# Products without a reader between TensorE's last products: a fused stack of four graph layers

## The diff under test

In the slots b >= NB, behind each turn of the state and each product rel, z and y, TensorE runs four fp16 products of a 128x128 block of `v_hi` with 512 columns of it. They write bank `p_r`, which nobody reads any more. Ahead of them TensorE waits until the last reader of `p_r` among the gates is done. With the slots of the last batch, that is behind two of the four turns, and behind all four z, y and rel: 14 places, 56 products.

```diff
+WARM = 4
...
+            spare = v_hi[:, :, :, :].rearrange("p l k c -> p (l k c)")
+
+            def keep_busy(b):
+
+                if b >= NB:
+                    ge(pe, r_ready, S * NB)
+                    for _ in range(WARM):
+                        pe.matmul(p_r[:, :], spare[:, 0:P], spare[:, 0:W], start=True, stop=True)
...
                     turn(p_b, lambda c: h_st[:, g, P * c:P * c + P], C).then_inc(hT_ps, 1)
                     read_by("b", v2_done, G * q + g + 1)
+                    keep_busy(b)
...
                     last.then_inc(rel_ps, 1)
                     read_by("a", rel_ready, G * q + g + 1)
+                    keep_busy(b)
...
                     last.then_inc(z_ps, 1)
                     read_by("b", zT_ready, G * q + g + 1)
+                    keep_busy(b)
...
                     last.then_inc(y_ps, 1)
                     read_by("a", v3_done, G * q + g + 1)
+                    keep_busy(b)
```

## The computation

```python
x = LN(x + L0(x, adj))        # log map, adj @ x_tan, exp map, projection
x = LN(x + L1(x, adj, mask))  # five steps of a gated recurrent unit over (adj != 0)
x = LN(x + L2(x, adj))        # D^-1/2 adj D^-1/2 @ (x @ W.T + b), adj without its diagonal in D
x = LN(x + L3(x, adj))        # h = LN(x)*gamma + beta; x + relu((adj @ h) @ W_rel + b_rel + h @ W_root)
```

## The kernel as it stood

| what | value |
|---|---|
| median of 3 runs | 1060.96 us |
| profiled execution, its time | 1059.56 us |
| profiled execution, its span | 1057.8 us |
| TensorE busy, whole span | 963.2 us (91%) |
| last gate product ends | about 1004.2 us |
| first product z (L1096) begins, half the columns per us of full speed | 1011.15 us |
| first product y (L1125) ends | 1017.36 us |
| last product y begins, ends | 1024.35, 1026.41 us |
| first rel (L1087) begins, ends | 1029.47, 1031.56 us |
| second rel ends | 1038.02 us |
| last convolution ends, span ends | 1049.24, 1057.8 us |

### Profiler output for the unedited kernel

One profiled execution on the slowest core, in us unless ns is written; L12 is line 12 of the kernel. 1 busy time (PEld: TensorE's weight loads), 2 busy tenths in 40 slices (PEclk: granted clock), 3 DMA queues, 4 the chain that ended last, 5 costly groups with the idle time before them and its releaser, 6 DMA issues.

```text
span 1057.8 us, 20798 instructions
## 1 busy us (share of the span) xinstructions
PE 963.2 (91%) x6252; PEld 604.3 (57%) x6252; DVE 858.2 (81%) x2742; ACT 877.5 (83%) x1994; POOL 787.0 (74%) x1070
## 2 busy tenths in 40 slices
PE   5498989999999989999899999999899998999955
PEld 3344645675556645576556755566455754666455
DVE  4657698888987898978988889878989789868665
ACT  7687989878998789788998789987898889976643
POOL 4755888778795897868886897958978688865472
PEclk9699999999999999999999999999999999999978
DMA  5244352324623454324523335234533332233201
GB/s 122 43 110 108 79 123 51 81 69 102 121 45 87 90 114 87 81 56 105 128 44 81 88 84 119 55 77 97 123 71 82 71 90 51 51 83 98 60 1 41
DMA packets 233534, 86.43 MB, mean 82 GB/s; under 512 B 173904, under 2 KB 225232, under 8 KB 233424
## 3 DMA queue, kind: packets, MB, share of 16 engines
q1 hardware_dynamic: 231968, 84.38, 35.8%
q10 hardware_dynamic: 1456, 0.72, 0.3%
HBM read 17.90 MB, written 8.39 MB: 25 GB/s over the span
## 4 chain that ended last, share of the span: by engine, by line
PE 39%; DVE 22%; POOL 19%; ACT 9%; issue 9%; DMA 1%; DVEq 0%; POOLq 0%; SPq 0%; ACTq 0%
POOL hs_st L577 5%; POOL d_s L495 5%; DVE h_st L845 3%; DVE p_z L841 3%; DVE res L901 3%; PE p_b L1065 3%; PE p_b L1066 3%; PE p_agg L1029 3%; PE p_a L1087 3%; DVE st L778 3%; POOL deg_pre L583 3%; PE p_n L1011 3%; POOL ball L565 2%; PE p_r L1015 2%; PE p_r L1012 2%
## 5 line engine op out<-in xcount | busy, mean ns | idle before, releaser
L577 POOL TENSOR_TENSOR hs_st<-h_st,hs_st 128x512 f16<-128x512 f32 x128 | 149.4, 1168 | 162.8 <-ACT hs_st L684 162.8
L831 DVE SCALAR_TENSOR_TENSOR p_n<-p_n,bias_hn,r_s 128x512 f32<-128x512 f32 x160 | 120.9, 756 | 119.4 <-ACT r_s L631 119.3
L495 POOL TENSOR_TENSOR d_s<-h_st,c_s 128x512 f32<-128x512 f32 x128 | 162.7, 1271 | 31.1 <-ACT c_s L704 31.0
L631 ACT ACTIVATE r_s<-p_r,bias_rz,down 128x512 f32<-128x512 f32 x160 | 125.0, 781 | 6.4 <-PE p_r L1015 6.3
L679 ACT ACTIVATE p_z<-p_z,bias_rz,down 128x512 f32<-128x512 f32 x160 | 119.8, 749 | 10.3 <-PE p_z L1015 9.0
L704 ACT ACTIVATE c_s<-p_n,bi,down 128x512 f32<-128x512 f32 x160 | 124.0, 775 | 0.3 <-PE p_n L1015 0.3
L684 ACT ACTIVATE hs_st<-h_st 128x512 f16<-128x512 f32 x128 | 80.2, 626 | 49.7 <-DVE h_st L845 49.5
L841 DVE TENSOR_TENSOR p_z<-p_z,d_s 128x512 f32<-128x512 f32 x160 | 110.5, 691 | 6.0 <-POOL d_s L495 4.8
L845 DVE TENSOR_TENSOR h_st<-p_z,c_s 128x512 f32<-128x512 f32 x160 | 110.6, 691 | 5.5
L835 DVE TENSOR_TENSOR agg_lo<-p_agg,agg_hi 128x512 f16<-128x512 f32 x160 | 109.2, 683 | 3.7 <-ACT agg_hi L638 1.6
L624 ACT ACTIVATE res<-res,ln 128x128 f32<-128x128 f32 x256 | 105.4, 493 | 6.6 <-POOL ln L539 4.9
(11 more groups left out here) (207 smaller groups left out, 2901.4 us busy)
## 6 DMA issues: line engine op xcount, KB each, us to landing
x_in<-in_x_dram SPq DMA_DIRECT2D x32, 256.0 KB, 3.4
adj_in<-in_adj_dram SPq DMA_DIRECT2D x32, 256.0 KB, 2.9
x_post<-x_pre SPq DMA_DIRECT2D x32, 256.0 KB, 2.5
adjT_post<-adjT_pre SPq DMA_DIRECT2D x32, 256.0 KB, 2.5
out_dram<-v SPq DMA_DIRECT2D x32, 256.0 KB, 2.5
n_st<-hs_st SPq DMA_TRANSPOSE x128, 3.1
hs_first<-n_first SPq DMA_TRANSPOSE x32, 3.6
res<-in_L_gnn_weight_dram ACTq DMA_DIRECT2D x1, 320.0 KB, 5.7
```

What stands on the lines that cost most here:

```text
L495: pool.tensor_tensor(d_s[:, u % 2], h_old[:, u % G], c_s[:, u % 2], ALU.subtract).then_inc(d_ready, 1)
L577: pool.tensor_tensor(hs_st[:, u % G, 1], h_st[:, u % G], hs_st[:, u % G, 0], ALU.subtract)\
L631: act.activation(r_s[:, t % 2], p_r[:, :], ACT.Sigmoid, bias=bias_rz[:, 0:1], scale=down[:, 0:1])\
L831: dve.scalar_tensor_tensor(out=p_n[t % 2][:, :], in0=p_n[t % 2][:, :], scalar=bias_hn[:, 0:1], in1=r_s[:, t % 2], op0=ALU.add, op1=ALU.mul ...
```

## A guess before measuring

After the last gates one chain with TensorE's fp32 products on the path bounds the kernel, partly at half clock. +1.6 - 4.3 + 0.2 gave about 2.5 us less, drawn down a little to 1058.0 us, range 1054.3 to 1061.0.

## On the chip

The kernel needs nearly the same time, 0.33% less.

With the change the kernel takes 1056.75 us, the median of 6 runs (1056.29 to 1057.00), against 1060.88 us of before in 6 runs (1059.24 to 1061.06). The ratio is 0.9967, with a 95% interval of 0.9956 to 0.9977: 4.1 us less of the median, or 0.33%. The profiled execution took 1056.29 us, its span is 1054.5 us, and the mean granted clock over the span is 0.990 against 0.979.

What follows compares the result with a forecast made beforehand.

Steps and rivals of the forecast that it cites:

- the second rel: Late in the tail's second half-clock period: 1.2 us would become 0.9 us at full clock, ending near 1035.2 instead of 1038.0.
- the second slow stretch: Half clock from 1023.6 to 1037.1 us in the tail; forecast to vanish because TensorE is almost without a pause from 1011 us.
- the first fall: Clock drop to 0.50 at about 1010 us, after the last gates; forecast to stay, with y ending about 1.4 us later.
- some 6 us less: Forecast total gain if the clock drop at 1010 us also went; it drew the forecast down a little.
- the second stretch: Turn, rel, turn, convolution and rel from 1023.6 us, all at full clock: 4.3 us saved.
- The first rel: Product rel between the two turns in the tail: 2.1 us would become 0.9 us at full clock.
- The two turns: State turns in the tail's later half-clock period: each would go from 1.1 to 0.5 us at full clock.
- The convolution: Tail step between the last turn and the last rel: 3.4 us would become 1.8 us at full clock.
- The set behind each rel: Added 0.9 us of products hiding in TensorE's 0.8 us wait for ScalarE's copy: 0.1 us lost per group.
- a loss of 1.6 us: Up to the last y: added sets run ahead of real work, so it ends near 1028.0 instead of 1026.4 us.
- The way to the other side: Clock falls in the tail anyway, most sets cost 0.8 us each on the path; near 1064 us; chance of slower 0.10.

## Review

### Why the prediction was right in its direction, and which steps missed

The main cause. The kernel became faster by 4.1 us (1060.88 to 1056.75 us, ratio 0.9967, interval 0.9956 to 0.9977) because the added products keep TensorE's granted clock at 1.00 (2.4 GHz) where it stood at 0.50 (1.2 GHz) from 1023.6 to 1037.3 us. Real fp32 products on the path of the last post work run there: from the end of the last y to the end of the second rel the kernel took 11.60 us before and 8.28 us after, 3.3 of the 3.6 us that the tail lost in the two traces. That it is their work and not the instructions is shown by the same 56 products cut from 512 columns to 8: with them the clock fell twice in the tail again and the kernel took 1060.35 us against 1060.20 (ratio 0.9999, interval 0.9990 to 1.0009). The traces differ by 3.3 us in the time of the kernel and the medians by 4.1 us; the other 0.8 us were not traced.

That fits the Trainium skill, "TensorE: Matmul & The Clock Gate", Part 1, "What's actually happening": the throttled clock is the default, and activity releases it. The trace agrees: the clock was 0.50 behind the pauses of before, and 1.00 once these pauses were filled.

Right: the second slow stretch would go, because TensorE is almost without a pause there. It went in the trace of the change, and also in that of the kernel without the two sets behind the turns, where the clock had fallen at the start of the tail.

Missed: that the first fall, near 1010 us, would stay, so that the first y would end 1.4 us later and the last y near 1028.0 us. In the trace the clock held, the first y ended at 1017.0 us and the last at 1026.5 us. The prediction took two sets in 6 us as too little work. The expected picture came only when these two sets were left out: in the traced execution the clock then stood at 0.50 from about 1008 to 1018 us, and the first y ended 15.05 us behind the start of the last gate product, against 12.88 us with the whole change. The median of that kernel was 1057.92 us, near the 1058.0 us that was forecast. Against the kernel before taken beside it, it saved 2.3 us where the whole change saves 4.1 us against its own; by the ratios (0.9979 and 0.9967) the two are 1.3 us apart, by the medians 1.2 us, by these savings 1.8 us. The intervals of the two ratios overlap a little (0.9969 to 0.9988 and 0.9956 to 0.9977), but the slowest of the six runs of the whole change (1057.00 us) is faster than the fastest of these ten (1057.33 us). So some 1.2 to 1.8 us hang on the two sets behind the turns.

Missed too: that without the first fall it would be some 6 us less. The clock held, and the gain was 4.1 us. Three things took the rest. First, counted from the last gate product, the first z ended 0.9 us sooner, but the next step, ScalarE's copy of it, waited: in the order of its program ScalarE first finished the norm of another group, at 1013.2 us before and 1013.5 us after. Second, the sets cost time. The set ahead of the first y took 0.86 us, all that the second z saved (2.05 to 1.13 us). Between the first and the last y it was 9.46 us with four products in a place and 8.12 us with two. Without any sets there, in the kernel that kept only those behind the turns, it was 8.13 us, as VectorE then sets the pace with 2.85 us per group, while TensorE with its sets of four needs 3.51 us. So the price of the sets of four was 1.3 us in this stretch. Against the kernel before, whose last y still ran at half clock, the forecast put this stretch 0.2 us longer, and 0.4 us was measured. Third, the second stretch gave less than was put down for it.

Mis-sized: the saving in the second stretch was put at 4.3 us and measured 3.3 us. Two of its prices were those of products right behind others. The first rel went from 2.07 to 1.16 us, 0.9 and not 1.2 us: it stands behind a pause, where eight such products take 1.13 to 1.16 us at full clock, as a y at 1018.65 us took 1.13 us in the kernel before. The two turns were put at 0.6 us less each, with 0.5 us at full clock; behind a pause a turn takes 0.63 us, in the kernel before too (at 1038.78 us). The first saved 0.45 us up to the start of the rel, and the second 0.42 us with its pause, counted from the end of the first rel to the start of the convolution. And VectorE now got to the last y's result 0.45 us after it was there, as it was still at the statistics of the group before; before the change it had waited for that y. That put the first turn 0.4 us further behind the y. The convolution (1.6 us) and the second rel (0.3 us) saved what was forecast.

The set behind each rel was put at 0.1 us lost per group, 0.2 us in the sum. It cost nothing: two turns are 4.09 us apart at full clock in the kernel before (1038.78 and 1042.87 us) and with the change (1031.42 and 1035.51 us).

The forecast's sum is nearer than its steps. Up to the last y it had a loss of 1.6 us, and the traces show a gain of 0.25 us; from there to the second rel it had 1.0 us more of gain than they show. The two errors partly cancel, and that is luck. A small misreading does not bear on this: the second slow stretch ended at 1037.3 us, not 1037.1 us.

The way to the other side was that the clock falls all the same and the sets run at half clock on the path, near 1064 us. It did not come. With eight products in each place the kernel took a like time for another reason: the clock stayed up, but it took 1063.53 us, 6.8 us more than with four, as 1.7 us per place is longer than most of the pauses.

Not settled: how surely the two sets behind the turns hold the clock. The kernel that has them and no others ran the same products up to 1010 us, and in its profiled execution the clock fell at 1010.4 us, for 3.4 us. The six runs of the whole change lie within 0.7 us (1056.29 to 1057.00 us), and the one with a trace, in which the clock held, is the fastest. So a fall as dear as that without the two sets is not to be seen in the others; whether a short one comes there was not traced.

### What to carry to other kernels

Where a kernel ends in a chain through several engines, read the granted clock stretch by stretch: products without a reader can pay where TensorE's real products on the path ran at half clock behind pauses. Keep such a set within the pause that it stands in, since all beyond it delays real work; here two products in a place did as well as four (1056.35 and 1056.75 us), and eight lost more than the clock gave (1063.53 us). And look at what the faster product hands its result to: one that is ready sooner gains nothing while the next engine is still at other work.

### What the runs showed of the hardware that was not expected

The clock can fall or hold behind the same work. Two kernels with the same products up to 1010 us, at times within 0.1 us, differed in their traces: with the whole change the clock stayed at 1.00, with the sets behind the turns alone it fell at 1010.4 us. The ten runs of the latter lie between 1057.08 and 1060.88 us, while the six of the whole change lie within 0.7 us. Another pair shows it for the time of the fall. The kernel before and the one without the sets behind the turns run the same products from the last gate up to the first z. The clock fell at 1010.0 us in the first and at 1007.8 us in the second, 6.2 and 3.1 us behind the start of the last gate product. Each of these is one traced execution.

The Trainium skill says in "TensorE: Matmul & The Clock Gate", Part 1, "What's actually happening", that the point at which the clock rises in the warm-up varies from run to run of a kernel. No kernel here was traced twice, so the traces do not show that; what they show is the like for a fall, between two kernels with the same products ahead of it.
